# Transposes ahead of independent products in the last four layers of a four-block cross-attention network

## What was changed

In the causal layer the first half of tile 0's probabilities is turned between tile 1's value product and its output product, and tile 1's tokens for the table layer before tile 0's output product. In the table layer tile 0's tokens are turned before the sixth gate and up product, and tile 1's tokens for the last attention before the last down product. VectorE takes tile 1's sum and norm after the eighth of the twelve inner products instead of after the eleventh. In the last attention tile 0's tokens are turned between the two matmuls of the second score unit, and tile 1's tokens for the expert layer before the last two products of tile 0's output. In the expert layer the last two groups of hidden values of tile 0 are turned inside the down product that uses them.

```diff
--- before.py
+++ after.py
@@ -755,11 +755,13 @@
                                         start=n == 0 and i == 0, stop=n == HC - 1 and i == 1)
                 ins.then_inc(outs, 1)
 
-        def unit_scores(n, u):
+        def unit_scores(n, u, between=None):
             t, half = units[u]
             if u >= 2:
                 pe.wait_ge(subtracted, softmaxed(n) + u - 1)
             for k in range(KD):
+                if between and k == 1:
+                    between()
                 ins = pe.matmul(score_banks[n][u % 2][:, :], xnT[:, k, t * P:(t + 1) * P], keys[n][:, k, half * BANK:(half + 1) * BANK],
                                 start=k == 0, stop=k == KD - 1)
             ins.then_inc(scores, 1)
@@ -780,17 +782,19 @@
             go(out1)
             output(1, values[1], (turned[-1], pieces.n))
 
-        def attention3():
-            for t in TILES:
-                moved(turn_tokens(t))
-                for u in range(4):
-                    if units[u][0] == t:
-                        unit_scores(3, u)
+        def attention3(turned):
+            moved(turned)
+            unit_scores(3, 0)
+            behind = []
+            unit_scores(3, 1, lambda: behind.append(turn_tokens(0)))
+            moved(behind.pop())
+            unit_scores(3, 2)
+            unit_scores(3, 3)
             turned = [turn_probs(1, half) for half in range(HALVES)]
-            behind = []
             output(1, values[3], turned, lambda: behind.append(turn_probs(0, 0)))
             behind.append(turn_probs(0, 1))
-            output(0, values[3], behind)
+            output(0, values[3], behind, lambda: behind.append(turn_tokens(1)))
+            return behind[-1]
 
         def ffn_thought(fold3, out3):
 
@@ -948,7 +952,7 @@
             pe.wait_ge(subtracted, softmaxed(2) + 2)
             busy(ps_out[0], 6)
             for t in TILES:
-                for half in range(HALVES):
+                for half in range(1 - t, HALVES):
                     turn_probs(t, half)
                 if t == 1:
                     busy(ps_out[0], 4)
@@ -959,15 +963,20 @@
                         ins = pe.matmul(o[32 * (p % 4):32 * (p % 4 + 1), (p // 4) * P:(p // 4 + 1) * P], a2w["vbd"][:, p, :],
                                         attnT[:, t, p, :], start=True, stop=True)
                     return ins
-                moved(piece(mm))
+                mixed = piece(mm)
                 if t == 1:
+                    turn_probs(0, 0)
                     pe.wait_ge(subtracted, softmaxed(2) + 3)
+                else:
+                    turned = turn_tokens(1)
+                moved(mixed)
                 for ch in range(2):
                     ins = pe.matmul(ps_out[t][:, 0:D], a2["oT"][:, ch, t * P:(t + 1) * P], a2w["wout"][:, ch, :],
                                     start=ch == 0, stop=ch == 1)
                 ins.then_inc(outs, 1)
-
-        def ffn_table():
+            return turned
+
+        def ffn_table(turned):
             def gate_up(i):
                 t, n = TILES[i // IC], i % IC
                 if i >= 4:
@@ -987,23 +996,24 @@
                                     start=n == 0, stop=n == IC - 1)
                 ins.then_inc(outs, 1)
 
-            turned = turn_tokens(1)
             pe.wait_ge(chosen, 7 * CHUNKS)
             moved(turned)
-            for i in range(IC):
+            for i in range(IC - 1):
                 gate_up(i)
-            moved(turn_tokens(0))
+            turned = turn_tokens(0)
+            gate_up(IC - 1)
+            moved(turned)
             for i in range(IC, IC + 2):
                 gate_up(i)
             down(1)
             for i in range(IC + 2, 2 * IC):
                 gate_up(i)
+            turned = turn_tokens(1)
             down(0)
-
-        def ffn_experts():
-            def route(t, meanwhile=lambda: None):
-                turned = turn_tokens(t)
-                meanwhile()
+            return turned
+
+        def ffn_experts(turned):
+            def route(t, turned):
                 moved(turned)
 
                 def mm(o):
@@ -1036,17 +1046,21 @@
 
             def down(t, turned):
                 for e in range(NE):
+                    if e in (2, 4) and len(turned) < 3:
+                        turned.append(turn_hidden(t, e // 2))
                     if e % 4 == 0:
                         moved(turned[e // 4])
                     ins = pe.matmul(ps_out[t][:, 0:D], f3["hT"][:, t, e * EI:(e + 1) * EI], f3["down"][:, e, :],
                                     start=e == 0, stop=e == NE - 1)
                 ins.then_inc(outs, 1)
 
-            route(1)
+            route(1, turned)
             arrived(pe, "f3")
             for i in range(3):
                 gate_up(i)
-            route(0, lambda: gate_up(3))
+            turned = turn_tokens(0)
+            gate_up(3)
+            route(0, turned)
             for i in range(4, GROUPS + 1):
                 gate_up(i)
             turned = [turn_hidden(1, g) for g in range(2)]
@@ -1057,7 +1071,6 @@
             turned = [turn_hidden(0, 0)]
             for i in range(GROUPS + 3, 2 * GROUPS):
                 gate_up(i)
-            turned += [turn_hidden(0, g) for g in range(1, 3)]
             down(0, turned)
 
         pe.wait_ge(constants_set, 1)
@@ -1067,10 +1080,10 @@
         ffn_ternary(fold1)
         attention1(fold1, out1)
         ffn_thought(fold3, out3)
-        causal_attention(out3)
-        ffn_table()
-        attention3()
-        ffn_experts()
+        turned = causal_attention(out3)
+        turned = ffn_table(turned)
+        turned = attention3(turned)
+        ffn_experts(turned)
 
 
     @block.scalar
@@ -1355,15 +1368,15 @@
             act.activation(sg4[0:r, i % 4, :], quad[i % 4][0:r, 0:P], ACT.Silu).then_inc(gu_silu, 1)
 
         turn_tokens(1)
-        for i in range(IC):
+        for i in range(IC - 1):
             table_gate(i)
         turn_tokens(0)
-        for i in range(IC, 2 * IC):
+        for i in range(IC - 1, 2 * IC):
             table_gate(i)
 
+        turn_tokens(1)
         load_table(ACT.Exp)
-        for t in TILES:
-            turn_tokens(t)
+        turn_tokens(0)
         exponents()
         load_table(ACT.Silu)
 
@@ -1821,7 +1834,7 @@
             dve.wait_ge(gu_silu, i + 1)
             dve.tensor_tensor(f2_hT[0:r, n, t * P:(t + 1) * P], sg4[0:r, i % 4, :], quad[i % 4][0:r, P:2 * P], ALU.mult)\
                 .then_inc(gu_h, 1)
-            if i == 2 * IC - 2:
+            if i == IC + 1:
                 add_out(1, gates[:, 6:7])
                 norm(1)
         add_out(0, gates[:, 6:7])
```

## What the kernel has to compute

```python
x = x + tanh(g_xattn[0]) * L0_xattn(layernorm(x), ctx);  x = x + tanh(g_ffn[0]) * L0_ffn(layernorm(x))  # ternary
x = x + tanh(g_xattn[1]) * L1_xattn(layernorm(x), ctx);  x = x + tanh(g_ffn[1]) * L1_ffn(layernorm(x))  # thought
# the four layers that the change touches; x is 256 tokens x 256, ctx 64 x 64, 16 heads
x = x + tanh(g_xattn[2]) * L2_xattn(layernorm(x), ctx)   # causal: softmax(mask(q k.T / 4)) v, then Wout
x = x + tanh(g_ffn[2]) * L2_ffn(layernorm(x))            # table: w = lut[idx]; down(silu(gate(x)) * up(x)), inner size 688
x = x + tanh(g_xattn[3]) * L3_xattn(layernorm(x), ctx)   # softmax(xn @ keys) @ values, keys and values folded earlier
x = x + tanh(g_ffn[3]) * L3_ffn(layernorm(x))            # router, best 2 of 8 experts plus a shared one, inner size 128
```

## The kernel as it stood

| what | value |
|---|---|
| time, median of 3 | 279.8 us (279.6 to 280.13) |
| profiled execution, own time | 279.73 us |
| its span | 277.9 us |
| TensorE matmul, busy | 256.5 us, 92% |
| VectorE, busy | 171.1 us, 62% |
| ScalarE, busy | 149.0 us, 54% |
| GpSimd, busy | 62.2 us, 22% |
| TensorE's share of the chain that ended last | 63% |
| spans of the 8 cores | 277.4 to 277.9 us |

### Profiler output for the unedited kernel

The page is one execution under the profiler, slowest core; times in us unless marked ns, Lnnn a source line. Parts: engine busy times, 40 slices in busy tenths (PEclk is TensorE's granted clock), DMA queues, the critical chain, the costliest instruction groups (busy, mean ns, idle before and its releaser), DMA issues.

```text
span 277.9 us, 4520 instructions; the slowest of 8 cores (277.4 to 277.9 us)
## 1 busy us (share of the span) xinstructions
PE 256.5 (92%) x1698; PEld 201.7 (73%) x1698; DVE 171.1 (62%) x434; ACT 149.0 (54%) x266; POOL 62.2 (22%) x83
## 2 busy tenths in 40 slices
PE   7899999888997989999999999999978998999995
PEld 6778667546887965578998799986558773765654
DVE  3170359897575756874877987697974147652320
ACT  0434545977445555676967979865344132343431
POOL 1061335752140010525011011032230001510000
DMA  6999999998279579340021000212940000000001
GB/s 145 311 318 335 340 295 216 284 320 259 84 205 226 179 237 276 96 149 0 2 70 32 1 4 0 79 74 64 330 119 2 0 0 0 0 2 0 0 1 38
DMA packets 7063, 35.38 MB, mean 127 GB/s; under 512 B 1313, under 2 KB 2593, under 8 KB 4674
## 3 DMA queue, kind: packets, MB, share of 16 engines
q1 hardware_dynamic: 7042, 35.10, 43.0%
HBM read 34.84 MB, written 0.26 MB: 126 GB/s over the span
## 4 chain that ended last, share of the span: by engine, by line
PE 63%; DVE 17%; ACT 9%; issue 6%; POOL 4%; DVEq 0%; POOLq 0%; ACTq 0%
PE ps_out L825 9%; PE ps_out L638 6%; PE ps_piece L648 4%; PE ps_piece L590 3%; PE ps_extra L657 3%; PE ps_score L1022 3%; PE ps_out L1041 3%; PE ps_piece L564 3%; PE ps_extra L1022 2%; POOL arena_d L415 2%; PE ps_score L978 2%; PE ps_score L763 2%; PE ps_score L685 2%; PE ps_extra L978 2%; PE ps_piece L669 1%
## 5 line engine op out<-in xcount | busy, mean ns | idle before, releaser
L400 POOL TENSOR_TENSOR rstd<-var_eps,neghalf 128x1 f32<-128x1 f32 x20 | 11.5, 576 | 80.8 <-DVE var_eps L1421 78.9
L415 POOL TENSOR_TENSOR arena_d<-arena_d 96x512 f32<-96x512 f32 x16 | 20.2, 1268 | 30.9 <-DVE arena_d L1567 30.9
L406 POOL TENSOR_TENSOR attn_at<-attn_at,srec 128x512 f32<-128x512 f32 (+1 forms) x16 | 15.6, 987 | 30.4 <-DVE srec L1458 30.4
L1565 DVE TENSOR_TENSOR arena_d<-ps_extra,arena_d 96x512 f32<-96x512 f32 x16 | 10.9, 681 | 16.2 <-PE ps_extra L657 15.8
L1084 ACT ACTIVATE arena_d<-ps_piece 128x512 f32<-128x512 f32 (+1 forms) x20 | 10.1, 504 | 19.0 <-PE ps_piece L669 8.2
L1160 ACT ACTIVATE arena_a<-arena_a,first,lut_step 128x512 f32<-128x512 uint8 (+1 forms) x27 | 19.5, 773 | 0.0
L1160 ACT ACTIVATE values_at<-arena_a,first,lut_step 128x512 f32<-128x512 uint8 (+1 forms) x24 | 17.3, 759 | 0.2
L1150 ACT ACTIVATE attn_at<-attn_at 128x512 f32<-128x512 f32 (+2 forms) x20 | 10.8, 542 | 12.2 <-DVE attn_at L1451 12.2
L825 PE MATMUL ps_out<-th_rhs,arena_c 128*128 128x128 f32 x128 | 16.3, 279 | 0.4 <-DVEq L1675 0.4
L648 PE MATMUL ps_piece<-xnT,arena_a 128*128 128x256 f32 x64 | 15.4, 386 | 1.2 <-ACT c L1084 0.7
L590 PE MATMUL ps_piece<-ranks,arena_b 128*128 128x128 f32 (+1 forms) x128 | 15.3, 274 | 0.9 <-ACT ranks L1084 0.5
(11 more groups left out here) (265 smaller groups left out, 605.4 us busy)
## 6 DMA issues: line engine op xcount, KB each, us to landing
arena_b<-in_a_kcq SPq DMA_DIRECT2D x2, 2304.0 KB, 24.4
arena_b<-in_a_wq SPq DMA_DIRECT2D x4, 1024.0 KB, 7.6
arena_a<-in_a_q SPq DMA_DIRECT2D x8, 448.0 KB, 13.9
arena_b<-in_f_gu SPq DMA_DIRECT2D x1, 2304.0 KB, 9.1
arena_a<-in_f_idx SPq DMA_DIRECT2D x1, 2144.0 KB, 10.4
arena_b<-in_a_wo SPq DMA_DIRECT2D x1, 2048.0 KB, 24.6
wo_first<-in_a_wo SPq DMA_DIRECT2D x2, 1024.0 KB, 17.8
arena_b<-in_a_wo SPq DMA_DIRECT2D x2, 1024.0 KB, 6.6
```

Of the source, the lines that this page charges most:

```text
L400: pool.tensor_tensor(rstd[:, t:t + 1], var_eps[:, t:t + 1], neghalf[:, 0:1], ALU.pow).then_inc(rstd_ready, 1)
L406: pool.tensor_tensor(a3, a3, srec[:, i, since:until].unsqueeze(2).broadcast_to([P, until - since, L]), ALU.mult)\
L415: pool.tensor_tensor(rot[:, h % ROTS], prod_cos[:, h % 2], prod_sin[:, h % 2], ALU.add).then_inc(rotated, 1)
```

## Expected

TensorE, almost without a break in program order from the causal layer on, was to have its gaps filled: 0.65 + 0.45 + 0.5 + 0.5 + 0.5 = 2.6 us less, so 277.2 us, 276.6 to 278.3 in 8 cases of 10.

## On the chip

The edit saved 1.3% of the run time.

The changed kernel took 276.24 us (276.12 to 276.25) beside 279.94 us for the kernel before: ratio 0.9868, 95% interval 0.9851 to 0.9885, so 3.7 us less (3.2 to 4.2). The forecast was 277.2 us with a range down to 276.6.

What follows compares the result with a forecast made beforehand.

Steps and rivals of the forecast that it cites:

- Causal layer: Causal layer: tile 1's transpose slips in before tile 0's output product, costing perhaps 0.1; gate and up follow without transpose and wait: 0.65 us.
- Table layer, tile 0: Table layer: products that are ready fill TensorE's wait for the copy of tile 0's transpose, gaining 0.45 us.
- The early sum and the first wait of the last attention: Last down product of the table layer loses VectorE's late factor, 0.25 us; last attention's first wait goes, 0.45; about 0.5 in all.
- The second wait of the last attention: Last attention: hiding this wait is worth nothing, as VectorE is dense from the second unit's maximum until the third unit's exponential.
- The forecast loss of 0.2: Last attention: the transpose now inside the second score unit delays that unit's maximum by about 0.2 us.
- Router: Before the router: TensorE's wait for ScalarE's copy of a transpose is filled with ready products, gaining 0.5 us.
- Last down product: Expert layer's last down product: two of nine products cover VectorE's delay before the last transposes, gaining 0.5 us.
- The way to the other side: Moved transposes wait for a normalisation with all products behind them; 0.7 us delays at five places give 280.7 us; slower 0.03.

## Afterwards

### Why the prediction named the cause and undersized the gain

The kernel went from 279.94 to 276.24 us, 3.7 us less, where 277.2 us (2.6 less) was forecast, with 276.6 as the low end. The direction was right and so was the main mechanism; the size was not.

**The main cause.** TensorE no longer stands still while ScalarE copies a transpose that only the next product needs; in front of the last transposes the wait that is gone was one for VectorE. Between the same two events of the last four layers, the start of tile 1's value product in the causal layer and the end of the last down product, the time fell from 71.54 to 67.79 us. Idle time of TensorE gave 2.76 us of the 3.75, and its busy time 0.99 with the same instructions. A trip here is two transposes, ScalarE's copy of them and the product that reads the copy; it is exposed where TensorE waits for the copy. The price of exposed trips was shown by adding six of them to the changed kernel: waited for ahead of the next product they made it 282.17 us, waited for behind it 277.43 us, so 4.7 us for six (4.4 by the spans of the cores), with the same instructions on each engine.

**The step that failed: the price of an exposed trip.** The prediction added up one term for each place. Those for tile 0 in the table layer, for the first wait of the last attention, for the router and for the last down product were TensorE's waits as the list of waits has them, 0.45 to 0.5 us each. That is only the time in which TensorE has no record at all. In the run with six added trips a period of the loop was 1.85 us with the wait ahead of the product and 1.11 behind it, so a trip costs 0.74: 0.47 of idle time, and 0.27 that both profiles book as busy. The chains of waits show one place of this in the kernels before and after the change. Before:

```profile
216.24 0.38 PE ps_piece L502 x2
216.65 0.39 ACT xnT L1084
217.04 0.04 issue
217.08 2.05 PE ps_extra L978 x16
```

After:

```profile
214.59 0.22 PE ps_piece L502 x2
214.80 1.00 PE ps_score L987 x8
```

Two transposes take 0.38 us of the chain where somebody waits for their result and 0.22 in a stream. The product behind a wait pays once more: in the loop it takes 0.99 us up to the next transposes after a wait and 0.89 in the stream. Its first weight load starts 0.11 us ahead of it in the stream and together with it after a wait.

The Trainium skill, "TensorE: Matmul & The Clock Gate", section "Step-by-step: what each phase is for", says why a row reads so: the drain of one matmul overlaps the fill of the next, and a single matmul can't hide it. The traces agree, with 0.38 against 0.22 us for the same two transposes.

**Term by term.**

- Causal layer, 0.65 forecast: 0.89 measured, the stretch up to the first gate and up product falling from 6.95 to 6.06 us. The forecast moved only tile 1's tokens, at a cost of 0.1 us for tile 0's output product. Three things happened. The moved transpose waited 0.81 us for its normalised tile, and tile 0's output product came 1.72 us behind its value product instead of 1.15, which is 0.57 and not 0.1. The other move in this layer, half of tile 0's probabilities turned while ScalarE copies tile 1's value product, had no term in the sum at all; tile 0's value product started 0.42 us earlier in the stretch (3.47 against 3.89 us). And the first gate and up product followed tile 0's output product after 0.87 us instead of 1.91. Together that is 0.42 less 0.57 plus 1.04; that it came near 0.65 is partly luck, as the term left out made up for the cost put too low. No run makes one of the two moves without the other.
- Table layer, tile 0, 0.45 forecast: 0.77 measured (6.55 to 5.78 us); this move alone on the kernel before gave 0.69.
- The early sum and the first wait of the last attention, with a loss of 0.2 further on, 0.5 forecast: 0.90 less 0.26, so 0.64 measured. Alone on the kernel before, the early sum gave 0.16 us where 0.25 was said (12.70 to 12.54 us in its stretch, 279.72 us in all). The forecast had set a weight load's idle time of 0.49 us against 0.24 without a wait, but the same weight load without its wait shows 0.33 in the changed kernel, which leaves 0.16. The first wait then gave the other 0.74 (12.54 to 11.80 us), the price of a trip in the loop. What the prediction did not say is that the sum carries the moved transpose: with the sum undone and the transposes left where the change puts them, TensorE stood 2.08 us before the transpose, and the cores at full granted clock had spans 2.1 us longer.
- The second wait of the last attention, worth nothing: right. With this one transpose put back, TensorE waits 0.47 us again, and the third unit's exponential comes 8.35 us behind the first score product with or without it. VectorE holds the pace there. The forecast loss of 0.2 came out in size (9.26 to 9.52 us), but by luck: it was put down to the transpose inside the second unit delaying that unit's maximum, and the maximum comes 4.01 us behind the first score product with the transpose there and 4.02 without. What the traces show is that the score products start earlier behind the down product, while VectorE first has to normalise tile 0 from that same down product: its first maximum comes 2.68 us behind the first score product, where it was 2.02.
- Router, 0.5 forecast: 0.63, and 0.11 more in the stretch after it, whose first product no longer follows a wait.
- Last down product, 0.5 forecast: 0.71 (10.08 to 9.37 us).

**The way to the other side** supposed delays of 0.7 us at five places where a moved transpose waits for a normalised tile. TensorE had such a wait at one, 0.81 us in the causal layer, and one of about 0.1 at the second unit's transpose, which started with VectorE's first maximum at 230.22 us; both lay inside the gains above. The range failed at its low end because the terms leaned the same way: the error in the price of one trip went into the term of every place where a trip was hidden, while the range was set as if the terms erred each for itself.

### What to carry to other kernels

Read the price of an exposed trip between engines from the chain, from the end of the last product before it to the start of the next one, and take off only what the moved instructions cost inside a stream; the idle column alone gave 0.47 us of 0.74 here. Then ask which engine sets the pace in that stretch: hiding the trip inside the softmax was worth nothing, as VectorE set it. And before a transpose is moved ahead of an independent product, see that its input is ready there: without the earlier sum one moved transpose waited 2.08 us and the cores took 2.1 us longer.

### What the runs showed of the hardware

TensorE's busy time is not the same for the same instructions at the same granted clock. One gate and up product with the two transposes was 1.11 us busy in a full stream and 1.38 us with one wait in each period, both at clock 1.00, and the last four layers lost 0.99 us of busy time to a change of order alone. In that loop 0.16 us of the 0.27 was the end of the transposes and 0.10 the start of the product, whose first weight load no longer ran ahead of it. The Trainium skill, "Perfetto Trace Analysis", section "Tensor Engine Instruction (MATMUL, LD_WEIGHTS)", calls the end of a TensorE record an estimate. No run here can tell how well a single end is placed; the starts of the loop's products, which lie 1.85 and 1.11 us apart, carry the price without it.
